# Layer 1 attention: queries and keys projected feature-major, with the score layout made by a round trip through device memory

### What does this kernel compute?

```python
def _layer_norm(x, eps=1e-05):
    mu = jnp.mean(x, axis=-1, keepdims=True)
    var = jnp.mean((x - mu) ** 2, axis=-1, keepdims=True)
    return (x - mu) * jax.lax.rsqrt(var + eps)
def _feature_map(x, gamma, beta):
    return _layer_norm(x * gamma + beta)
...
q = _feature_map(q, gamma, beta)      # per head, over its 16 features
k = _feature_map(k, gamma, beta)
q = q * D ** (-0.5)
attn = jnp.einsum('bqhd,bkhd->bhqk', q, k) ** 2
attn = jnp.where(mask, attn, 0.0)     # causal
o = jnp.einsum('bhqk,bkhd->bqhd', attn, v)
z = jnp.sum(attn, axis=-1)
o = o / (jnp.swapaxes(z, 1, 2)[..., None] + EPS)
...
h = _layernorm(x, axis=-1) * (1 + ca) + sa
x = x + ga * _L1_attn_ref(h, ...)
```

### What does the change do?

Layer 1's batch is projected with features on partitions: ScalarE normalises, TensorE transposes eight tiles, VectorE applies the modulation as a scalar per partition, and eight products of 128 features by 512 tokens give queries and keys. Their high and low parts are stored to device memory and loaded back, in pieces of 16 partitions, into Q, KA and KB. Sums of squares per head come from a product with a block matrix. The norm of the keys is multiplied into V and into its column of ones; the norm of the queries goes into the epsilon of the last division. The gather of layer 0's result gets eight buffers in place of two; GpSimd clears Q after it.

```diff
+GDEEP = 8
...
+        qk_mem = nc.dram_tensor("qk_mem", [B, 2, 2, P, 2, S], F32, kind="Internal").ap()
...
+        sb("BELOW", [P, 3 * (HN // 2) * S + TB * HN * (HD + 1) + 2 * 4 * S], F32, sh)
+        HATS = sb("HATS", [P, 4, D], F32, sh)
+        sh.close()
+        sh = ExitStack()
+        sb("BELOW2", [P, 3 * (HN // 2) * S + TB * HN * (HD + 1)], F32, sh)
+        STGR = sb("STGR", [P, 2, 2, S], F32R, sh)
+        HTR = sb("HTR", [P, 2, KC, S], F32R, sh)
+        sh.close()
+        HAT = [HATS[:, n, :] for n in range(4)]
+        HTT = [HTR[:, n, :, :] for n in range(2)]
+        HTW = flat[:, 6144:8192].rearrange("p (k c) -> p k c", k=KC)
+        STG = {what: [STGR[:, a, n, :] for n in range(2)] for a, what in enumerate("qk")}
+        SUMS = ON[0:32, 0:4, :].rearrange("p a d -> p (a d)")
+        SQR = ON[:, :, :].rearrange("p (g a) d -> p g (a d)", g=4)
+        MSQ = MR[:, 0, :].rearrange("p (t w h) -> p t w h", t=TB, w=2)
+        RK = MR[:, 1, :].rearrange("p (t w h) -> p t w h", t=TB, w=2)
...
-        G0 = ON[:, 0:4, :].rearrange("p (a c) d -> p a c d", a=2)
+        G0 = Q[:, 2:6, :].bitcast(F32).rearrange("p h (a c d) -> p (h a) c d", a=2, c=2)
...
+        UNIT_PARTS = [(c, what, h) for c, what in ((0, "q"), (0, "k"), (1, "q"), (1, "k")) for h in range(2)]
...
+        def staging_free(eng, L, b):
+            if L == 0:
+                stk_ka.wait(eng, (L, b, TB - 1, 1))
+                stk_kb.wait(eng, (L, b, TB - 1, 1))
+                return
+            for what in "qk":
+                stg_out[what].wait(eng, (L, b, 1))
+            v_mm.wait(eng, (L, b, TB - 1))
...
+            def staged_out(L, b, c, what):
+                stg_lo.wait(sp, (L, b, c, what, 1))
+                sp.dma_start(qk_mem[b, c, "qk".index(what)],
+                             STGR[:, "qk".index(what), :, :].bitcast(F32)).then_inc(stg_out[what].sem, 16)
+            def stacked_rows(L, b, c, what):
+                stg_out[what].wait(sp, (L, b, c))
+                src = qk_mem[b, c, "qk".index(what)].rearrange("(p h d) n s -> h n d p s", p=4, h=2)
+                for h in range(2):
+                    dst = (Q if what == "q" else K[h])[STK * h:STK * h + 3 * HD, 4 * c:4 * c + 4, :].bitcast(F32)
+                    for r, n in ((0, 0), (1, 0), (2, 1)) if what == "q" else ((0, 0), (1, 1), (2, 0)):
+                        sp.dma_start(dst[HD * r:HD * r + HD], src[h, n]).then_inc(qk_rows[c].sem, 16)
+            for b in range(B):
+                for c in range(2):
+                    staged_out(1, b, c, "q")
+                    staged_out(1, b, c, "k")
+                    if c == 0 and b:
+                        st_done.wait(sp, (1, b - 1, "st", NQ - 1, TB - 1, 3))
+                    elif b == 0:
+                        sp.wait_ge(q_zero, c + 1)
+                    stacked_rows(1, b, c, "q")
+                    stacked_rows(1, b, c, "k")
...
             for t in range(T):
-                if t >= 2:
-                    pool.wait_ge(g_used, t - 1)
+                if t >= GDEEP:
+                    pool.wait_ge(g_used, t - GDEEP + 1)
                 for c in range(2):
-                    pool.indirect_dma_start(G0[:, t % 2, c, :], None, slot_mem[:, :],
+                    pool.indirect_dma_start(G0[:, t % GDEEP, c, :], None, slot_mem[:, :],
                                             bass.IndirectOffsetOnAxis(ap=IX[:, c, t:t + 1], axis=0)
-                                            ).then_inc(gathered[t % 2], 16)
+                                            ).then_inc(gathered[t % GDEEP], 16)
+            pool.wait_ge(g_used, T)
+            for c in range(2):
+                pool.memset(Q[:, 4 * c:4 * c + 4, :].bitcast(F32), 0.0).then_inc(q_zero, 1)
             for b in range(B):
-                project(1, b)
...
+            def project_columns(L, b):
+                if b == 0:
+                    root(("A", L))
+                    w_ready.wait(act, L)
+                    mod_mm.wait(act, 2 * L)
+                else:
+                    pr_done.wait(act, (L, b - 1, TB - 1))
+                stats_ready.wait(act, ("A", L))
+                for t in range(TB):
+                    if t >= 4:
+                        xn_tr.wait(act, (L, b, t - 4))
+                    x_tile = b * TB + t
+                    act.activation(HAT[t % 4], X[:, x_tile, :], ACT.Identity, bias=SM[:, 4, x_tile:x_tile + 1],
+                                   scale=SM[:, 2, x_tile:x_tile + 1]).then_inc(xn_ready.sem, 1)
+                for h in range(2):
+                    for k in range(KC):
+                        cols = slice(512 * h, 512 * h + 512)
+                        ht_raw.wait(act, (L, b, h, k))
+                        act.activation(HTT[0][:, k, cols], HTW[:, k, cols], ACT.Copy).then_inc(htt_hi.sem, 1)
+                for n, (c, what, h) in enumerate(UNIT_PARTS):
+                    u = (L, b, c, what, h)
+                    qk_mm.wait(act, u)
+                    if c:
+                        stg_out[what].wait(act, (L, b, 0))
+                    src = PS[:, n % 4, :]
+                    act.activation(STG[what][0][:, 512 * h:512 * h + 512], src, ACT.Identity,
+                                   bias=BC[:, 0:1]).then_inc(stg_hi.sem, 1)
+                    if n >= 4:
+                        sum_mm.wait(act, (L, b) + UNIT_PARTS[n - 4])
+                    act.activation(SQR[:, n % 4, :], src, ACT.Square, bias=BC[:, 0:1]).then_inc(sq_ready.sem, 1)
...
-                            stk_kb.wait(act, (L, b, TB - 1, 1))
+                            staging_free(act, L, b)
                         src = scores_of(key, k)
...
             act.wait_ge(zero_t, 2)
             for t in range(T):
-                act.wait_ge(gathered[t % 2], 32 * (t // 2 + 1))
+                act.wait_ge(gathered[t % GDEEP], 32 * (t // GDEEP + 1))
                 if t >= 2:
                     act.wait_ge(g_used, t - 1)
-                act.activation(GT[:, t % 2, :], G0[:, t % 2, 0, :], ACT.Copy, scale=W01[:, 0, t:t + 1]).then_inc(g_first, 1)
+                act.activation(GT[:, t % 2, :], G0[:, t % GDEEP, 0, :], ACT.Copy, scale=W01[:, 0, t:t + 1]).then_inc(g_first, 1)
                 if t == 7:
                     high_weights(1)
-                rows = (slice(STK, P), slice(0, STK))[t % 2]
-                act.activation(K[t % 2][rows, t // 2, :].rearrange("p (a c) -> p a c", a=2),
-                               zero_rows[rows, None, :].to_broadcast([STK, 2, 2 * D]), ACT.Copy)
+                act.activation(K[t % 2][:, t // 2, :].rearrange("p (a c) -> p a c", a=2),
+                               zero_rows[:, None, :].to_broadcast([P, 2, 2 * D]), ACT.Copy)
             for L, b in UNITS[2:]:
-                project(L, b)
...
-                for b in range(B):
+                if n == 2:
+                    src = PS[:, 3, 256:264].rearrange("p (w k b) -> p w k b", w=2, k=KC)
+                    dve.tensor_copy(MODT[:, 0, :, :], src[:, 0, :, :]).then_inc(mod_ready.sem, 1)
+                    dve.tensor_scalar(MODT[:, 1, :, :], src[:, 1, :, :], 1.0, None, ALU.add).then_inc(mod_ready.sem, 1)
+                for b in range(B if n != 2 else 0):
                     src = modulation_of(b)
                     dve.tensor_copy(MOD[:, b, 0:D], src[:, 0:D]).then_inc(mod_ready.sem, 1)
...
-                                  ALU.add).then_inc(w_folded, 1)
+                link(dve.memset(BLK[:, :], 0.0))
+                dve.tensor_reduce(BLK[:, 24:32], ident.rearrange("p (h c) -> p h c", c=HD), AX_X, ALU.add)
+                link(dve.tensor_reduce(BC[:, 1:2], GB[:, 1, :], AX_X, ALU.add))
+                link(dve.tensor_scalar(BC[:, 1:2], BC[:, 1:2], -1.0 / HD, None, ALU.mult))
+                link(dve.tensor_scalar(GB[:, 1, :], GB[:, 1, :], BC[:, 1:2], None, ALU.add))
+                link(dve.tensor_reduce(FS[:, 2, 0:HD], ident.rearrange("p (h c) -> p c h", c=HD), AX_X, ALU.add))
+                link(dve.tensor_tensor(FS[:, 3, 0:HD], FS[:, 2, 0:HD], GB[:, 1, :], ALU.mult))
+                dve.tensor_reduce(BC[:, 0:1], FS[:, 3, 0:HD], AX_X, ALU.add).then_inc(w_folded, 1)
             def low_weights(L):
...
-            def feature_map(b, t):
-                fm_sq.wait(dve, (b, t))
-                link(dve.tensor_reduce(FS[:, 3, :], SQ[t % 2].rearrange("p (h c) -> p h c", c=HD), AX_X, ALU.add))
-                dve.tensor_scalar(FS[:, 0, :], FS[:, 3, :], 1.0 / HD, LN_EPS, ALU.mult, ALU.add).then_inc(fm_in.sem, 1)
-                fm_out.wait(dve, (b, t))
-                link(dve.reciprocal(FS[:, 4, :], FS[:, 1, :]))
-                refine(FS[:, 4, :], FS[:, 0, :], FS[:, 5, :])
-                link(dve.tensor_scalar(FS[:, 4, 0:HN], FS[:, 4, 0:HN], 0.25, None, ALU.mult))
-                dve.tensor_tensor(TQ[t % 2].rearrange("p (h c) -> p h c", c=HD),
-                                  PS[:, 2 + t % 2, :].rearrange("p (h c) -> p h c", c=HD),
```

(169 more changed lines are left out.)

6 lines of the change are left out of this document (removed).

### What did one profiled run look like?

How to read it: one execution, slowest core, us unless ns; L and a number is a source line. 1 busy time by engine, 2 the same in 40 slices (tenths; PEclk the granted TensorE clock), 3 DMA queues, 4 the chain that set the end, 5 groups by cost and what they waited for, 6 DMA issues and landing times.

```text
span 2208.1 us, 31144 instructions
## 1 busy us (share of the span) xinstructions
PE 1869.2 (85%) x9994; PEld 1394.5 (63%) x9994; DVE 1322.2 (60%) x3190; ACT 670.7 (30%) x1215; POOL 606.1 (27%) x922
## 2 busy tenths in 40 slices
PE   4798877987379999961788788699999999999998
PEld 3544464444268889951544544478878877887886
DVE  7776257664723333346655646676676667667667
ACT  2435543554322222224664555310010011001000
POOL 5212351223636454025333433310101001010100
PEclk8889998998589999985899889799999999999999
DMA  9100000001323332121000000100000000000001
GB/s 360 45 3 2 2 1 2 2 3 65 110 89 100 109 97 67 32 80 45 1 1 1 1 1 14 40 29 19 29 10 29 19 20 24 24 19 20 29 9 38
DMA packets 57370, 87.94 MB, mean 40 GB/s; under 512 B 6548, under 2 KB 40854, under 8 KB 57240
## 3 DMA queue, kind: packets, MB, share of 16 engines
q1 hardware_dynamic: 51000, 61.35, 8.3%
q0 software_dynamic: 6240, 24.91, 3.5%
HBM read 56.74 MB, written 29.49 MB: 39 GB/s over the span
## 4 chain that ended last, share of the span: by engine, by line
PE 69%; DVE 15%; ACT 7%; issue 5%; POOL 3%; DMA 2%; SPq 0%; DVEq 0%; POOLq 0%; ACTq 0%
PE PS L1655 47%; PE PS L1772 6%; PE PS L1785 6%; ACT PR L983 3%; PE PS L1692 3%; DVE MP L1258 2%; PE PS L1743 2%; POOL slot_mem L824 1%; PE PS L1882 1%; DVE AC L1588 1%; PE PS L1666 1%; ACT KA L955 1%; DMA ON<-slot_mem,IX 1%; PE PS L1676 1%; DVE PR L1316 1%
## 5 line engine op out<-in xcount | busy, mean ns | idle before, releaser
L1588 DVE SCALAR_TENSOR_TENSOR AC<-PS,WP,AC 128x256 f32<-128x256 f32 x896 | 392.7, 479 | 205.1 <-PE PS L1655 199.9
L1655 PE MATMUL PS<-EH,XH 128*128 128x512 f32 x1024 | 410.2, 401 | 0.3
L1655 PE MATMUL PS<-EH,XL 128*128 128x512 f32 x1024 | 404.6, 395 | 0.0
L1655 PE MATMUL PS<-EL,XH 128*128 128x512 f32 x1024 | 404.4, 395 | 0.0
L983 ACT ACTIVATE PR<-PS 128x1024 f32<-128x1024 f32 (+4 forms) x448 | 268.6, 654 | 223.2 <-PE PS L1772 223.0
L871 POOL TENSOR_TENSOR EL<-ER,EH 128x1024 fp32r<-128x1024 f32 x32 | 77.4, 2417 | 639.2 <-ACT EH L1080 639.2
L788 POOL TENSOR_SCALAR_AFFINE_SELECT PR<-PR 128x128 f32<-128x128 f32 x512 | 147.2, 295 | 381.4 <-ACT PR L983 321.5
L1258 DVE TENSOR_REDUCE MP<-PS 128x1 f32<-128x512 f32 (+3 forms) x384 | 195.3, 551 | 89.9 <-PE PS L1696 68.2
L1655 PEld LDWEIGHTS PS<-EH,XL 128*128 128x128 f32 x1024 | 192.9, 188 | 45.7
L1655 PEld LDWEIGHTS PS<-EH,XH 128*128 128x128 f32 x1024 | 192.9, 188 | 45.6 <-DVE AC L1588 2.0
L1655 PEld LDWEIGHTS PS<-EL,XH 128*128 128x128 f32 x1024 | 193.1, 189 | 42.5
(11 more groups left out here) (289 smaller groups left out, 3014.2 us busy)
## 6 DMA issues: line engine op xcount, KB each, us to landing
slot_mem<-OT SPq DMA_DIRECT2D x68, 256.0 KB, 3.0
ER<-in_ew SPq DMA_DIRECT2D x64, 256.0 KB, 2.8
R<-in_w POOLq DMA_DIRECT2D x12, 896.0 KB, 5.1
RW<-in_w POOLq DMA_DIRECT2D x6, 896.0 KB, 5.7
XT<-slot_mem SPq DMA_DIRECT2D x39, 128.0 KB, 2.1
slot_mem<-YO SPq DMA_DIRECT2D x39, 128.0 KB, 1.7
R<-in_w SPq DMA_DIRECT2D x4, 896.0 KB, 6.2
X<-in_x SPq DMA_DIRECT2D x1, 2048.0 KB, 12.2
```

Source lines behind the costliest of these rows:

```text
L1588: dve.scalar_tensor_tensor(out=acc, in0=PS[:, 2 + t % 4, e * D:(e + 1) * D], scalar=weights[:, t, e:e + 1], in1=acc, op0=ALU.mult, op1=ALU ...
L1655: ins = pe.matmul(out_, a, w, start=first and n == 0, stop=last and n == len(pairs) - 1, skip_group_check=True)
```

### How long did it take before?

| | before |
|---|---|
| median of 3 runs | 2211.1 us (2208.28 to 2217.71) |
| profiled execution, its own time | 2209.75 us |
| profiled execution, span | 2208.1 us |
| PE busy | 1869.2 us (85%) |
| DVE busy | 1322.2 us (60%) |
| ACT busy | 670.7 us (30%) |
| POOL busy | 606.1 us (27%) |
| mean granted clock of TensorE | 0.925 |

### Faster or slower?

The kernel now needs 1.4% less time.

| | after | before, in the same comparison |
|---|---|---|
| median of 4 runs | 2180.86 us (2178.64 to 2182.21) | 2211.82 us (2208.28 to 2217.71) |
| ratio | 0.9863, 95% interval 0.9847 to 0.988 | 1 |
| profiled execution: its own time, span | 2178.64 us, 2177.0 us | |

What follows compares the result with a forecast made beforehand. The prediction took one dependent chain per token tile, about 8 us each, not a busy engine, as the bound where the change acts. Gains of 2 x 19 + 9 = 47 us gave 2164 us, range 2134 to 2192.

Steps and rivals of the forecast that it cites:

- Step 1: Layer 1, before each batch's attention: projection through device memory takes 40 to 49 us, not 62 to 66, gaining 16 to 22.
- Step 2: Gather before layer 1: eight buffers let 32 issues run on end and end that stage 8 to 10 us earlier.
- Step 3: Layer 1, each batch: the second 3 MB of row loads hide behind the attention's first half; no separate saving given.
- the way to lose: Copies into 16 partitions at half rate or less: 7 MB take 80 us, kernel about 2255 us; chance of slower 0.05.

### Why was the prediction right on the side and too large in size?

The forecast was 2164 us with a range of 2134 to 2192; measured were 2180.86 us against 2211.82, ratio 0.9863 (0.9847 to 0.988). The direction and the mechanism held; two terms of the sum were too large, and the larger of them came as near as it did partly by luck.

**Main cause of the gain.** The per-tile chain of layer 1's projection, ahead of each batch's attention, was replaced by a shorter one on 512 columns. From its first transposes, batch 0 gets to its first probabilities in 52.4 us instead of 63.2, batch 1 in 52.4 instead of 65.2: 23.6 of the 31 us by the two traces. The gather with eight buffers gives 6 us net, and 2 us lie ahead of anything that was changed. That the gather is the smaller part was shown by taking it back to two buffers: 2191.53 us, still 0.8% under the kernel before. The prediction put the time down to the length of the chain and not to a busy engine. The trace bears that out for the kernel before, where the busiest engine, TensorE, worked 47.8 of batch 0's 63.2 us. But the change also took work away: in that stretch VectorE's busy time fell from 40.7 to 18.6 us, ScalarE's from 36.6 to 14.6 and GpSimd's from 24.3 to none. No run shows how much of the gain is the shorter chain and how much the work that is gone.

**Step 1, a batch takes 40 to 49 us to its attention instead of 62 to 66, a gain of 16 to 22 us each.** Mis-sized: it took 52.4 us in both, gains of 10.7 and 12.9 us. (By its own terms the gain lay between 13 and 26 us; 19 was put into the sum.) The sum took the transfers as 30 to 40 us, hoping that several in flight would overlap, and the work ahead of the first store as 9 us. Measured were 40.7 us from the issue of the first store to the first probabilities and 11.7 us ahead of it. So the saving that was hoped for from several in flight did not come, and the start was 2.7 us longer.

That the 40 us without overlap came out is luck, for two errors in the price per byte made up for each other. The price was read off loads that fill 128 partitions, 896 KB in 5.1 us or 180 GB/s, and applied both to the stores and to the row loads, which bring queries and keys back from device memory and fill 16 partitions each. By it the 4 MB of stores take 23 us and the 3 MB of loads 17.5. The second store, out of 128 partitions, moved 415 GB/s, at which 4 MB are 10 us. The narrow loads moved 118 GB/s with the DMA engines busy all the time, so 3 MB took about 27 us, and the second store, on the same queue, had to follow them. The prediction named the narrow destination only as the way to lose, at half the rate or less; the rate was two thirds. Its 80 us for that case put all 7 MB at the low rate, though only 3 of them go into 16 partitions.

This was tested. With the same bytes, rows and queue, but 64 partitions for each load, the row loads moved 214 GB/s, the batches took 40.9 and 41.9 us and the kernel 2157.13 us. With 128 partitions it was 398 GB/s, 39.1 us in batch 0 and 2154.1 us. In both, the scores were of other rows than the reference's, since the rows land in another order; the engines ran as many instructions as in the change. So the narrow loads cost 21 to 24 us of the kernel's time (with 64 partitions the ratio to the kernel before is 0.9769 instead of 0.9863, and the time 2157.13 us instead of 2180.86). Beyond 64 partitions little is left, as the first scores then wait for the products that make V, the values, and no longer for the loads.

The Trainium skill, page "SBUF — State Buffer", section "Door 1: The DMA port swizzle (why `[64,N]` ≈ `[32,N]`)", says that a DMA's bandwidth follows the number of ports that its partitions reach, and gives asymptotes of about 109 GB/s for partitions 0 to 15, 218 for 0 to 63 and 436 for all 128. By that page, 3 MB into 16 partitions at a time would take 29 us, an estimate. The traces come within a tenth of its figures: 118, 214 and 398 GB/s.

**Step 2, the gather ends 8 to 10 us earlier.** The deep gather does give that: with two buffers its stretch took 69.9 us, with eight 60.8. But against the kernel before the gain was 6.0 us. What the sum left out is that the change had also given GpSimd two clears of Q, 7.0 us, that run just when VectorE makes the statistics; two of VectorE's operations on 128x16 elements took 1.97 and 2.49 us. With the clears held back they took 0.17 us each and the stretch 56.7 us, 4.1 us less and 10.1 us less than in the kernel before. That the kernel as a whole would gain them was not resolved: 2177.7 us, ratio 0.9851 (0.9821 to 0.9882).

**Step 3, the second 3 MB of row loads in each batch hide behind the first half of the attention.** They did: TensorE waited for row loads only twice, ahead of each batch's first score, 19.1 us together. What was left out is the start: after its wait for the rows, TensorE ran the first scores at a granted clock of 0.50 (1.2 GHz) from 1080 to 1090 us, and the attention of batch 0, up to its last addition to X, took 115.3 us instead of 113.1. With loads into 64 partitions the clock was 0.98 at that place, and the attention took 113.6 us. That the clock costs the 2 us is likely but not shown: no run changed it alone, and in the kernel before it was 0.78 in the first 10 us of scores.

### What carries over to other kernels?

A transfer's price belongs to its shape. Take it from a row with the same number of partitions, not only of the same size, and a layout step that fills memory in strips of 16 partitions should be priced at the rate of such strips. Price stores and loads apart: a total that fits can hide two wrong prices. A round trip through device memory pays if its whole length, with the stores that must clear a shared buffer, is shorter than the chain that it replaces; after it, look at what the engines wait for, here 9.4 us of idle TensorE with the projection already done. When work is moved to an idle engine, check what runs beside it.

### What did the runs show of the hardware?

- Rate of the row loads, by the partitions of one transfer: 16 partitions 118 GB/s, 64 partitions 214, 128 partitions 398, each with the DMA engines' time fully taken. Stores of 1 MB out of 128 partitions moved 415 GB/s. Twelve narrow transfers were queued at once, for strips in both halves of the partitions, and did not add up to more.
- VectorE's `tensor_scalar` on 128x16 elements in SBUF stood still while GpSimd cleared memory: one ended at 1021.41 us, the other at 1024.89, and the two clears, 6.99 us from 1017.87, ended at 1024.86. The `tensor_tensor` operations between them took 0.17 to 0.18 us. With the clears held back, the two operations took 0.17 us each. The Trainium skill, page "SBUF — State Buffer", section "Who interferes with whom", says that VectorE in a two-port mode, which `tensor_scalar` can enter, and GpSimd exclude each other for a whole instruction; the trace agrees.
- One gather of 128 rows costs GpSimd 0.94 to 1.16 us, in one case 2.17, and 0.30 us to the next one. 32 in a row took 42.5 us (968.60 to 1011.09). VectorE took up the last gathered rows only at 1017.33 us, so VectorE and not the issue ended that stretch.
